# Five fixed jumps with a loop of single jumps, and tile 0 of the combined weight in three f32r passes

### What is the reference?

```python
# layer 0, the conditioned weight: codebook quantisation with LoRA
lora_delta = lora_B @ lora_A * (32.0 / 64)
cb = codebook / max(abs(codebook))                  # 32 codes, unsorted random
wg = (weight + lora_delta).reshape(O, I // 128, 128)
normalized = wg / exp(scale_log)
thresholds = (cb[:-1] + cb[1:]) * 0.5
idx = searchsorted(thresholds, normalized, side='left')
w_eff = cb[idx] * exp(scale_log) + lora_delta        # 512 x 512
y = x @ w_eff.T                                      # x: 1024 tokens x 512
# layer 0, the 4-bit weight
w = (q4_levels / 15) * 2 * s2 - s2
x = x + y @ w.T + bias
# layer 1: linear with per-batch LoRA, then a gated FFN of width 1792
c = x @ W.T + b + LoRA(x);  x = x + (silu(c @ Wg.T) * (c @ Wu.T)) @ Wd.T
```

### What was edited?

The loop runs one jump per pass, at least one, from the sixth jump on: with the count n there are max(n - 5, 1) passes behind five fixed jumps, where there were max(n - 5, 2) >> 1 pairs behind six. The looped diagonal has one buffer (two parts) in place of two. The order in which the halves use the places of `above` is new, with separate semaphore counts for the looped low halves. The fifth fixed diagonal is made by GpSimd. The third LoRA sum on VectorE stands ahead of a compare. Tile 0 of the combined weight gets f32r parts and three passes as the other tiles; the roundings of `w1` are moved behind those of `x`.

```diff
-FIXED = 6
+FIXED = 5
 LOW, HIGH = slice(0, 2), slice(2, 4)
-RING_LOW = ((0, LOW), (1, LOW), (0, HIGH), (1, HIGH), (0, LOW), (1, LOW))
-RING_HIGH = ((0, LOW), (0, HIGH), (1, LOW), (1, HIGH), (0, HIGH), (1, LOW))
+RING_LOW = ((0, LOW), (1, LOW), (0, HIGH), (1, HIGH), (0, LOW))
+MORE_LOW, MORE_HIGH = (1, LOW), (0, HIGH)
+RING_HIGH = ((1, HIGH), (0, LOW), (1, LOW), (0, HIGH), (1, HIGH))
...
-        diag = sb("diag", [P, 2, 2, P], F32R)
+        diag = sb("diag", [P, 2, P], F32R)
...
-            [("w2t_hi", [P, KT - 1, D], F32R), ("w2t_lo", [P, KT - 1, D], F32R)],
+            [("w2t_hi", [P, KT, D], F32R), ("w2t_lo", [P, KT, D], F32R)],
...
ScalarE
+            def diagonal(e):
+                act.wait_ge(s["high_used"], e - 3)
+                diagonal_part(0, e)
+                diagonal_part(1, e)
...
             with act.Fori(0, more) as j:
-                diagonal(2 * j + 6, 2 * j + 6, 0)
-                diagonal(2 * j + 7, 2 * j + 7, 1)
+                diagonal(j + FIXED)
...
             coded(0)
+            w2t_high(0)
             coded(1)
-            act.wait_ge(w1_in, 16)
-            w1_high(0)
-            w1_high(1)
+            act.wait_ge(s["high_used"], more + 4)
+            w01_high(0)
+            w2t_high(1)
             w01_high(1)
-            w2t_high(1)
...
VectorE
-            dve.tensor_scalar(njump[:, :], peak[:, :], -5.0, 2.0, ALU.add, ALU.max).then_inc(s["pairs_made"], 1)
+            dve.tensor_scalar(njump[:, :], peak[:, :], -float(FIXED), 1.0, ALU.add, ALU.max).then_inc(s["more_made"], 1)
...
-            dve.tensor_scalar(npairs[:, :], njump[:, :], 1, None, ALU.logical_shift_right).then_inc(s["pairs_made"], 1)
...
             compare_low(2)
+            add_lora(3)
             compare_low(3)
-            add_lora(3)
             compare_low(4)
-            compare_low(5)
...
             with dve.Fori(0, more) as j:
-                compare(2 * j + 6, 2 * j + 6, 0)
-                compare(2 * j + 7, 2 * j + 7, 1)
+                compare_more(j + FIXED)
...
+            compare_high(1)
+            compare_high(2)
             dve.wait_ge(s2_in, 32)
             dve.wait_ge(s["levels"], 1)
             dequantised(0)
-            compare_high(1)
-            compare_high(2)
             compare_high(3)
             with_lora(0)
             compare_high(4)
-            compare_high(5)
-            with_lora(1)
+            w2t_low(0)
+            dve.wait_ge(s["high_used"], more + FIXED)
+            w01_low(0)
             levels(1)
             dve.wait_ge(s["levels"], 2)
             dequantised(1)
-            dve.wait_ge(s["high_used"], 2 * more + 8)
+            with_lora(1)
+            w2t_low(1)
             w01_low(1)
+            dve.wait_ge(s["high_used"], more + (2 + FIXED))
             dequantised(2)
-            w2t_low(1)
-            dequantised(3)
             with_lora(2)
             w2t_low(2)
             w01_low(2)
+            dequantised(3)
             with_lora(3)
...
TensorE
             with pe.Fori(0, more) as j:
-                add_jump(2 * j + 6, 0)
-                add_jump(2 * j + 7, 1)
+                add_more(j + FIXED)
...
-                    if t == 0:
-                        pe.matmul(wc[k][:, :], w01[:, 0, at], w2t[:, 0, :], start=True, stop=False)
-                    else:
-                        mm = three(wc[k][:, :], w01_hi[:, t, at], w01_lo[:, t, at],
-                                   w2t_hi[:, t - 1, :], w2t_lo[:, t - 1, :], False, t == KT - 1)
+                    mm = three(wc[k][:, :], w01_hi[:, t, at], w01_lo[:, t, at],
+                               w2t_hi[:, t, :], w2t_lo[:, t, :], t == 0, t == KT - 1)
```

More of the change, by code:

```diff
@@ L28 @@
 WARM_MORE = 3
-WARM_FILL = 1
 TINY = 1e-8
@@ L51 @@
 C_N = C_BM + TG
-FIXED = 6
+FIXED = 5
 LOW, HIGH = slice(0, 2), slice(2, 4)
-RING_LOW = ((0, LOW), (1, LOW), (0, HIGH), (1, HIGH), (0, LOW), (1, LOW))
-RING_HIGH = ((0, LOW), (0, HIGH), (1, LOW), (1, HIGH), (0, HIGH), (1, LOW))
+RING_LOW = ((0, LOW), (1, LOW), (0, HIGH), (1, HIGH), (0, LOW))
+MORE_LOW, MORE_HIGH = (1, LOW), (0, HIGH)
+RING_HIGH = ((1, HIGH), (0, LOW), (1, LOW), (0, HIGH), (1, HIGH))
+MORE_MAX = CODES - 1 - FIXED
 def build_program(nc, a, out):
@@ L95, in build_program @@
         njump = sb("njump", [P, 1], I32)
-        npairs = sb("npairs", [P, 1], I32)
         diag_fixed = sb("diag_fixed", [P, FIXED, 2, P], F32R)
-        diag = sb("diag", [P, 2, 2, P], F32R)
+        diag = sb("diag", [P, 2, P], F32R)
         slog = sb("slog", [P, KT * CG], F32)
@@ L186, in build_program @@
                  "gact_made", "h_made", "h_hi_made", "h_lo_made", "down_done", "out_made", "jump_read",
-                 "jump_hi_made", "jump_lo_made", "pairs_made")
+                 "jump_hi_made", "jump_lo_made", "more_made", "more_low")
         s = {n: sem(n) for n in names}
@@ L248, in _ @@
             fixed_part(3, 1, jump_lo, 3)
-            fixed_part(5, 0, jump, CODES + 5)
-            fixed_part(5, 1, jump_lo, 5)
+            fixed_part(4, 0, jump, CODES + 4)
+            fixed_part(4, 1, jump_lo, 4)
             pool.wait_ge(slots_in, 16)
@@ L277, in _, with diagonal_part @@
             act.activation(scale[:, :], slog[:, :], ACT.Exp).then_inc(s["scale_made"], 1)
-            def diagonal_part(i, col, parity):
+            def diagonal_part(i, col):
                 src, at = (jump, col + CODES) if i == 0 else (jump_lo, col)
-                act.activation(diag[:, parity, i, :], con[:, C_ID:C_ID + P], ACT.Copy,
+                act.activation(diag[:, i, :], con[:, C_ID:C_ID + P], ACT.Copy,
                                scale=src[:, bass.ds(at, 1)]).then_inc(s["diag_made"], 1)
[L285 to L288, removed]
+            def diagonal(e):
+                act.wait_ge(s["high_used"], e - 3)
+                diagonal_part(0, e)
+                diagonal_part(1, e)
             def fixed_part(e, i, src, col):
@@ L325, in _ @@
             first_part(1, jump_lo, 0)
-            for e in (1, 2, 4):
+            for e in (1, 2):
                 fixed_part(e, 0, jump, CODES + e)
@@ L330, in _ @@
             by_scale(3)
-            act.wait_ge(s["pairs_made"], 2)
-            more = act.value_load(npairs[0:1, 0:1], min_val=1, max_val=CODES // 2 - 3)
+            act.wait_ge(s["more_made"], 1)
+            more = act.value_load(njump[0:1, 0:1], min_val=1, max_val=MORE_MAX)
             with act.Fori(0, more) as j:
-                diagonal(2 * j + 6, 2 * j + 6, 0)
-                diagonal(2 * j + 7, 2 * j + 7, 1)
+                diagonal(j + FIXED)
             for t in range(KT):
@@ L341, in w2t_high @@
                 act.wait_ge(s["w2t_made"], t + 1)
-                act.activation(w2t_hi[:, t - 1, :], w2t[:, t, :], ACT.Copy).then_inc(s["w2t_hi_made"], 1)
+                act.activation(w2t_hi[:, t, :], w2t[:, t, :], ACT.Copy).then_inc(s["w2t_hi_made"], 1)
             def coded(t):
                 if t < 2:
-                    act.wait_ge(s["low_used"], 2 * more + 6)
+                    act.wait_ge(s["more_low"], more + 1)
                 else:
-                    act.wait_ge(s["high_used"], 2 * more + 8)
+                    act.wait_ge(s["high_used"], more + (2 + FIXED))
                 for g in range(CG):
@@ L388, in _ @@
                 act.wait_ge(s["wc_done"], k + 1)
-                act.wait_ge(s["w01_lo_made"], KT - 1)
+                act.wait_ge(s["w01_lo_made"], KT)
                 act.activation(wc_hi[:, k, :], wc[k][:, :], ACT.Copy, scale=2.0 / 15.0).then_inc(s["wc_hi_made"], 1)
@@ L392, in _ @@
                 x_high(1, k)
-            w1_high(2)
-            w1_high(3)
+            act.wait_ge(w1_in, 16)
+            for k in range(KT):
+                w1_high(k)
             for k in range(KT):
@@ L618, in compare_high, with compare_more @@
                 parity, place_of = RING_HIGH[e]
[L619 to L622, removed]
+                if e == 0:
+                    dve.wait_ge(s["low_used"], 4)
+                elif e == 1:
+                    dve.wait_ge(s["low_used"], 5)
+                elif e == 2:
+                    dve.wait_ge(s["more_low"], more + 1)
                 else:
-                    dve.wait_ge(s["high_used"], 2 * more + e)
+                    dve.wait_ge(s["high_used"], more + (e - 1))
                 dve.tensor_scalar(above[:, parity, place_of, :], q[:, HIGH, :], jump[:, e:e + 1], None, ALU.is_gt
                                   ).then_inc(s["above_high"], 1)
-            def compare(e, col, parity):
-                dve.wait_ge(s["low_used"], e - 1)
-                dve.tensor_scalar(above[:, parity, LOW, :], q[:, LOW, :], jump[:, bass.ds(col, 1)], None,
+            def compare_more(e):
+                parity, place_of = MORE_LOW
+                dve.wait_ge(s["low_used"], 2)
+                dve.wait_ge(s["more_low"], e - 4)
+                dve.tensor_scalar(above[:, parity, place_of, :], q[:, LOW, :], jump[:, bass.ds(e, 1)], None,
```

(67 more changed lines are left out.)

### What did one profiled run look like?

One profiled execution on the slowest core, in us unless ns is written; L12 is line 12 of the kernel. 1 busy time (PEld: TensorE's weight loads), 2 busy tenths in 40 slices (PEclk: granted clock), 3 DMA queues, 4 the chain that ended last, 5 costly groups with the idle time before them and its releaser, 6 DMA issues.

```text
span 249.0 us, 3436 instructions
## 1 busy us (share of the span) xinstructions
PE 243.8 (98%) x1122; PEld 198.8 (80%) x1122; DVE 116.1 (47%) x226; ACT 110.7 (44%) x214; POOL 21.3 (9%) x31
## 2 busy tenths in 40 slices
PE   7899999999999999999999999999999999999995
PEld 3477688888889888888888888888888888888894
DVE  4999989996322223233322223334422333222255
ACT  2784889652222515334433533443443344344230
POOL 1456464000000000000000000000000000000000
PEclk9999999999999999999999999999999999999999
DMA  5996239970000000000000000000400000000005
GB/s 172 277 333 211 62 65 388 394 254 0 0 3 0 0 0 0 0 3 1 0 0 0 0 0 0 0 0 0 168 4 0 0 0 0 0 0 0 0 0 168
DMA packets 10863, 15.58 MB, mean 63 GB/s; under 512 B 3620, under 2 KB 6692, under 8 KB 10852
## 3 DMA queue, kind: packets, MB, share of 16 engines
q1 hardware_dynamic: 9732, 13.77, 17.2%
q0 software_dynamic: 832, 1.57, 1.8%
q10 hardware_dynamic: 288, 0.11, 0.2%
HBM read 13.35 MB, written 2.10 MB: 62 GB/s over the span
## 4 chain that ended last, share of the span: by engine, by line
PE 95%; DVE 2%; ACT 1%; issue 0%; DVEq 0%; ACTq 0%
PE bank L1030 20%; PE bank L1029 20%; PE bank L1073 9%; PE bank L1075 9%; PE bank L953 9%; PE bank L954 8%; PE bank L955 8%; PE bank L918 4%; PE bank L926 2%; PE bank L970 1%; PE bank L1061 1%; PE bank L1063 1%; PE bank L1045 1%; PE bank L1044 1%; PE bank L878 1%
## 5 line engine op out<-in xcount | busy, mean ns | idle before, releaser
L1030 PE MATMUL bank<-c_lo,gu_w 128*128 128x512 f32 x216 | 84.0, 389 | 0.0
L1029 PE MATMUL bank<-c_hi,gu_w 128*128 128x512 f32 x216 | 84.0, 389 | 0.0
L821 DVE TENSOR_TENSOR h<-gact,bank 128x512 f32<-128x512 f32 x27 | 18.6, 688 | 85.4 <-PE bank L1030 84.5
L1030 PEld LDWEIGHTS bank<-c_lo,gu_w 128*128 128x128 f32 x216 | 40.6, 188 | 8.4
L1029 PEld LDWEIGHTS bank<-c_hi,gu_w 128*128 128x128 f32 x216 | 40.5, 188 | 8.4
L1073 PE MATMUL bank<-h_hi,d_w 128*128 128x512 f32 x104 | 40.5, 389 | 0.0
L1075 PE MATMUL bank<-h_lo,d_w 128*128 128x512 f32 x104 | 40.5, 389 | 0.0
L476 ACT ACTIVATE gact<-bank 128x512 f32<-128x512 f32 x27 | 16.2, 598 | 43.1 <-PE bank L1030 43.1
L482 ACT ACTIVATE h_hi<-h 128x512 fp32r<-128x512 f32 x27 | 17.1, 632 | 40.8 <-DVE h L821 40.8
L825 DVE TENSOR_TENSOR h_lo<-h,h_hi 128x512 fp32r<-128x512 f32 x27 | 18.7, 692 | 9.8 <-ACT h_hi L482 9.8
L1075 PEld LDWEIGHTS bank<-h_lo,d_w 128*128 128x128 f32 x104 | 19.5, 188 | 4.1
(11 more groups left out here) (148 smaller groups left out, 324.2 us busy)
## 6 DMA issues: line engine op xcount, KB each, us to landing
x<-in_x SPq DMA_DIRECT2D x4, 512.0 KB, 12.8
wg_raw<-in_wg SPq DMA_DIRECT2D x1, 1792.0 KB, 9.2
wu_raw<-in_wu SPq DMA_DIRECT2D x1, 1792.0 KB, 14.3
wd_raw<-in_wd SPq DMA_DIRECT2D x1, 1792.0 KB, 18.4
out_t<-x SPq DMA_DIRECT2D x7, 256.0 KB, 2.3
w<-in_w SPq DMA_DIRECT2D x4, 256.0 KB, 4.1
w_raw<-in_w SPq DMA_DIRECT2D x1, 1024.0 KB, 16.4
q<-in_q SPq DMA_DIRECT2D x1, 512.0 KB, 6.7
```

Of the source, the lines that this page charges most:

```text
L821: dve.tensor_tensor(h[:, parity, :], gact[:, parity, :], bank[2 * parity + 1][:, :], ALU.mult).then_inc(s["h_made"], 1)
L1029: pe.matmul(bank[2 * parity + part][:, :], w, c_hi[:, k, tok], start=(k == 0), stop=False)
L1030: mm = pe.matmul(bank[2 * parity + part][:, :], w, c_lo[:, k, tok], start=False, stop=(k == KT - 1))
```

### What were the times without the change?

| | |
|---|---|
| median of 3 runs | 250.8 us |
| the profiled execution | 250.74 us, span 249.0 us |
| PE (TensorE matmul) busy | 243.8 us, 98% of the span |
| DVE (VectorE) busy | 116.1 us, 47% |
| ACT (ScalarE) busy | 110.7 us, 44% |
| chain that ended last, by engine | PE 95%, DVE 2%, ACT 1% |
| granted TensorE clock | 1.00 over the span |
| L926 matmuls (looped jumps) | x16, 4.0 us |
| L918 matmuls (fixed jumps) | x48, 11.7 us |
| L970 matmuls (tile 0, fp32) | x8 (two records for each of 4 matmuls), 3.6 us |

### Faster or slower?

The kernel now needs 1.1% less time.

The changed kernel takes 248.49 us, median of 20 runs (247.64 to 252.76), the kernel before 250.84 us (20 runs, 250.75 to 251.64). The ratio is 0.9892, 95% interval 0.9878 to 0.9905, which is 2.7 us less.

A forecast was written before the change was run, and what follows sets the result against it. TensorE bounds the stretch before the change, VectorE after: TensorE's 4.4 us gain is cut to about 1.8 us by VectorE's 3.0 us saved and 1.4 us added, and reaches the end; 249.0 us, range 248.2 to 250.4.

The forecast's parts named there:

- The count: Distinct bounds of the search tree: six or less likeliest, so six jumps applied after the change where eight were before.
- TensorE's share: Looped jumps and tile 0: TensorE loses 3.8 us of jumps, tile 0 takes 2.8 us, not 3.44; 4.4 us alone.
- The bound moves to VectorE: Ahead of the x product: VectorE becomes the bound, the start moves from 37.75 to 35.7 to 36.2, about 1.8 us left.
- VectorE's gain: Before the last residual: four compares off, 3.0 us, two subtractions on, 1.4 us; end from 33.76 to 32.2 to 32.7.
- The 3.5 us from the last residual to the first `wc_lo`: On VectorE ahead of the x product: four x_lo, 2.49 us, and the first wc_lo, ready 3.5 us after the residual.
- The way to a slower time: In the jump loop: count eight, later passes wait 0.7 us each, subtractions on the path; about 252.6 us; slower, chance 0.13.

### Why was the prediction right in its direction and too small in its size?

The measured outcome, 2.7 us less, is caused by the two empty jumps that are no longer applied. With the changed jumps alone and tile 0 still in fp32 the x product started 3.86 us earlier than before, counted from the first compare, and the kernel took 247.3 us, 1.5% less than the kernel before; with the three passes added it started 3.23 us earlier; and with eight jumps forced into the new loop the kernel took 254.2 us, 1.2% more than the kernel before. The new order of the instructions has a part in it: it took about 1 us of idle time off VectorE, which sets the start of the x product after the change. By this estimate the 3.2 us would have been about 2.2 without it.

Point by point:

- **The count.** The prediction took a count of six or less as likeliest, from the shape of the search tree, and so one pass and six jumps. Right: the trace after has one pass of 8 matmuls. It shows no more than that the count is six or less; whether the levels of the tree keep what the argument gave them, no run shows.
- **TensorE's share.** The prediction gave TensorE two jumps at 1.9 us each, 3.8 us, and 0.6 to 0.7 us for tile 0 (3.44 us down to 2.8). The jumps were sized right: 3.86 us with the jumps alone. Tile 0's 0.7 us is there on TensorE, since with neither residual nor fp32 the x product started 0.74 us earlier than with fp32. In the kernel before a plain fp32 matmul took 3.44 / 4 = 0.86 us against 0.23 us for an f32r pass, a factor of 3.8. The Trainium skill, "FP8 and Floating Point Precision", section "TensorE Precision Notes", says that a true FP32 product takes four passes through the array; the trace, with 3.8, is near it.
- **The bound moves to VectorE.** The prediction said that VectorE would be the bound after the change. Right. TensorE waited 0.24 us and 0.34 us for VectorE's residuals, and with the two residuals of tile 0 left out the x product started 1.37 us earlier. So the three passes lose: 0.7 us won on TensorE, 1.4 us spent on VectorE, 0.6 us slower together than fp32 for this tile.
- **The step that failed: VectorE's gain, sized from its busy time alone.** The prediction took off four compares (3.0 us), added two subtractions (1.4 us), and allowed something for ScalarE: the last residual 1.1 to 1.6 us earlier. It came 2.36 us earlier. The busy time did about what was said, 1.37 us less. The other 1.0 us was idle time of VectorE in the kernel before, which the prediction had left as it was without a reason: 0.6 us in front of the looped compares, where it waited for TensorE to free a place, and 0.7 us for ScalarE's `w01` of tile 3, less 0.3 us of shorter gaps that came in. Both waits went with the new order of the instructions, which the prediction had put at nothing, and not with the fewer jumps: with eight jumps forced into the new code neither came back. In that order the first looped compare has a free place at once, and the last dequantisation stands where VectorE had waited for tile 3. The 3.5 us from the last residual to the first `wc_lo` (the low part of the combined weight) had been carried over unchanged, but shrank to 3.0 us, mostly as a wait of 0.37 us for ScalarE went. The x product had started 0.5 us behind this `wc_lo`, because TensorE was still busy, and starts 0.1 us behind it now; these 0.4 us had been counted on. Together 3.2 us where 1.8 us were forecast.
- **The forecast time.** 249.0 us with 248.2 to 250.4 as the range. The median of 248.49 lies inside, but the ratio puts the kernel at 0.9892 x 250.84 = 248.1 us, just under it. That it came so near is luck in part: counted from the first compare the gain was 3.2 us, and the lowest times are 3.1 us apart. The profiled execution of the changed kernel was 0.86 us late at its first compare; what held up its other executions above the lowest time, no trace shows.
- **The way to a slower time.** The prediction named a count of eight, with a wait at the single diagonal buffer in each further pass, as the strongest way to a slower time. Its mechanism is real. With eight jumps forced the kernel took 254.2 us where 252.6 had been said (1.8 us above the kernel before); each further pass waited 0.96 us for its diagonal, not 0.7 us, and the x product started 2.5 us later than before, counted from the first compare.

### What carries over to other kernels?

Where a bound moves from one engine to another, don't add and subtract busy times on the new one: list also the idle times it had in the stretch and what ended each, since a new order of the instructions can take them away, here 1.0 us. A saving on the engine that is about to stop being the bound is worth nothing, and splitting operands for it on the engine that becomes the bound costs its full time. An earlier start eats the slack of loads that don't move with it, so look past the gain at what such a load holds up: with the two residuals left out TensorE waited 1.5 us in layer 1 in one execution, in part since the gathers there also came 1.6 us later, and with the gathers issued 6 us earlier the wait was gone.

### What did the runs show of the hardware that was not expected?

The first microseconds of TensorE differ from one execution to the next, ahead of all that was changed in the code. The timelines of the two profiled executions show it. The kernel before, 5 to 7 us:

```profile
4.95 0.68 PE L889 MATMUL bank<-idle 128*128 128x512 bf16 x2
5.47 1.88 PE L893 MATMUL bank<-lora 128*128 128x512 f32 x4
```

The kernel after, two windows of the same stretch, 5 to 9 us and 6 to 9 us, PE:

```profile
4.95 1.06 PE L893 MATMUL bank<-idle 128*128 128x512 bf16 x2
...
5.38 0.63 PE L893 MATMUL bank<-idle 128*128 128x512 bf16 x1
...
5.81 2.80 PE L897 MATMUL bank<-lora 128*128 128x512 f32 x4
```

The same two idle matmuls (they only keep TensorE busy) and two LoRA products start at 4.95 us in both; they end at 7.35 us in one and at 8.61 us in the other. In the execution after the idle matmuls start 0.43 us apart, the spacing of the lower of TensorE's two levels, 512 columns at 1.2 GHz; both kernels had kept TensorE busy with idle matmuls from 1.3 us on. Once it is fast, f32r matmuls follow each other every 0.23 us. The granted clock in the profile reads 1.00 for this stretch in both, so only the spacing shows it. The Trainium skill, "TensorE: Matmul & The Clock Gate", section "Wait — 56ns, not 53.3ns?", gives 426.7 ns from start to start of such matmuls on the cold array and 215.7 ns on the warm one; the 0.43 us agree with the first, the 0.23 us are near the second. How often this happens can't be read from one trace for each kernel, but the first compare started at 9.69 us in the kernel before, at 10.55 us in the changed one and at 9.71, 10.24, 9.80, 10.54 and 9.91 us in its five variants, and the 20 runs of the kernel before spread over 250.75 to 251.64 us, the same 0.9 us. Whether the changed kernel starts late more often than the one before isn't shown. A difference of less than that between two single executions says nothing of a change; the distance between two events behind the start does.
